# A graph layer with gather, matmul and scatter-add: the final wait moved to SyncE, the last pair of sums split, the spare rows left unfilled

## What was changed

SyncE loads the source indices ahead of the destination indices; the 768 KB DMA that wrote the spare rows is gone, and so is the wait for it. GpSimd no longer waits for the last adds; SyncE does. TensorE multiplies the first tile of the last pair between the two halves of the last tile's products, and orders the rest by high part first and low part last. VectorE stores the last sum, ScalarE the one before it.

```diff
@@ SyncE
+            sp.dma_start(src_i[:, :], src_cols).then_inc(src_loaded, 16)
             sp.dma_start(dst_i[:, :], dst_cols).then_inc(dst_loaded, 16)
-            sp.dma_start(src_i[:, :], src_cols).then_inc(src_loaded, 16)
...
-            sp.dma_start(out[N:N + 3 * P, :], x[0:3 * P, :]).then_inc(spare_filled, 16)
...
                 for j in range(COPY_SLOTS):
                     copy(n, j)
+            sp.wait_ge(scattered, 16 * TILES)
@@ GpSimd
-                    pool.wait_ge(spare_filled, 16)
...
-                    pool.wait_ge(ring_filled, t + 1)
+                    if t == TILES - 1:
+                        pool.wait_ge(last_filled, 1)
+                    else:
+                        pool.wait_ge(ring_filled, t + 1)
...
-            pool.wait_ge(scattered, 16 * TILES)
@@ VectorE
+            dve.wait_ge(agg_done, TILES)
+            nc.vector.tensor_copy(ring[:, (TILES - 1) % RING, :], agg_ps[1][:, :]).then_inc(last_filled, 1)
@@ ScalarE
                     store_sum(s - 3, 1, True)
+                    if s == TILES - 1:
+                        store_sum(s - 2, 0, True)
...
-                if triple:
+                if triple and s < TILES - 1:
                     store_sum(s - 2, 0, True)
...
-            for s in range(RING + 3 + XS * rounds, TILES + 2):
+            for s in range(RING + 3 + XS * rounds, TILES + 1):
                 step(s, s % XS, again=True)
+            act.wait_ge(scattered, 16 * (TILES - RING))
+            store_sum(TILES - 2, 0, True)
@@ TensorE
+            def first_half_of_last_pair(t):
+
+                pe.wait_ge(same_ready, t + 1)
+                pe.wait_ge(ring_filled, t)
+                pe.wait_ge(mlo_ready, t + 1)
+                nc.tensor.matmul(agg_ps[0][:, :], same[:, 0, :], m_hi[:, 0, :], start=True, stop=False)
+                nc.tensor.matmul(agg_ps[0][:, :], same[:, 0, :], m_lo[:, 0, :], start=False, stop=False)
+
+            def second_half_of_last_pair(t):
+
+                pe.wait_ge(same_ready, t + 2)
+                pe.wait_ge(mhi_ready, t + 2)
+                nc.tensor.matmul(agg_ps[0][:, :], same[:, 1, :], m_hi[:, 1, :], start=False, stop=False)
+                nc.tensor.matmul(agg_ps[1][:, :], same[:, 2, :], m_hi[:, 1, :], start=True, stop=False)
+                pe.wait_ge(mlo_ready, t + 2)
+                nc.tensor.matmul(agg_ps[0][:, :], same[:, 1, :], m_lo[:, 1, :], start=False, stop=True
+                                 ).then_inc(agg_done, 1)
+                nc.tensor.matmul(agg_ps[1][:, :], same[:, 2, :], m_lo[:, 1, :], start=False, stop=True
+                                 ).then_inc(agg_done, 1)
...
+            last_sum_of_triple(TILES - 5)
+            products(TILES - 1, 1, (0,))
+            first_half_of_last_pair(TILES - 2)
+            products(TILES - 1, 1, (1,))
+            second_half_of_last_pair(TILES - 2)
```

More of the change, by code:

```diff
@@ L112, in gnn_message_passing_kernel @@
         bias_loaded = sem("bias_loaded")
-        spare_filled = sem("spare_filled")
         copied = [sem(f"copied{j}") for j in range(COPY_SLOTS)]
@@ L145, in gnn_message_passing_kernel @@
         ring_filled = sem("ring_filled")
+        last_filled = sem("last_filled")
         def place(t, b):
@@ L636, in _ @@
                     step(s + d, (3 + d) % XS, pair=d % 2 == 1)
-            for s in range(3 + XS * rounds, TILES + 1):
-                in_triples = FIRST3 < s < TILES
-                step(s, s % XS, pair=s % 2 == 0 and (s <= FIRST3 or s == TILES),
+            for s in range(3 + XS * rounds, TILES - 1):
+                in_triples = FIRST3 < s
+                step(s, s % XS, pair=s % 2 == 0 and s <= FIRST3,
                      triple=in_triples and s > FIRST3 + 2 and (s - FIRST3) % 3 == 0,
                      rest=in_triples and s > FIRST3 + 3 and (s - FIRST3) % 3 == 1)
+            last_sum_of_triple(TILES - 5)
[3 more added lines that the diff above has]
+            second_half_of_last_pair(TILES - 2)
 def kernel(x, src, dst, L0_gnn_W, L0_gnn_b):
```

## The computation

```python
h = jnp.maximum(_layernorm(x, axis=-1), 0.0)
x_i = h[src]; x_j = h[dst]
m = jax.nn.relu(jnp.concatenate([x_i, x_j], axis=1) @ W.T + b)
return x + jax.ops.segment_sum(m, src, num_segments=50000)
```

## The kernel as it stood

| what | before |
|---|---|
| time, median of 3 runs | 754.32 us (753.96 to 754.37) |
| time of the profiled execution | 750.99 us |
| its span | 749.3 us |
| PE busy | 720.2 us (96%) |
| DVE / ACT / POOL busy | 592.4 / 470.8 / 365.2 us |
| chain that ended last | PE 96%, issue 2% |
| 13 to 22 us: granted clock, DMA | 0.74, 381 GB/s |
| 22 to 30 us: granted clock, DMA | 0.50, 376 GB/s |

### Its profile

The page is one execution under the profiler, slowest core; times in us unless marked ns, Lnnn a source line. Parts: engine busy times, 40 slices in busy tenths (PEclk is TensorE's granted clock), DMA queues, the critical chain, the costliest instruction groups (busy, mean ns, idle before and its releaser), DMA issues.

```text
span 749.3 us, 13064 instructions
## 1 busy us (share of the span) xinstructions
PE 720.2 (96%) x3508; PEld 590.7 (79%) x3508; DVE 592.4 (79%) x1994; ACT 470.8 (63%) x892; POOL 365.2 (49%) x305
## 2 busy tenths in 40 slices
PE   5699999999999999999999999999999999999992
PEld 4578888888888888888888888888888888888881
DVE  2688878878878888888888888888888788777861
ACT  2576576666666757657666666675765766666640
POOL 7433232222322323223157776767677777677622
PEclk9699999999999999999999999999999999999997
DMA  8999999999999999999967878787878787878735
GB/s 257 393 373 389 364 362 354 353 386 362 350 369 346 368 361 358 357 357 378 366 110 137 138 142 147 133 147 140 145 136 145 136 142 142 149 134 132 109 39 68
DMA packets 36401, 183.14 MB, mean 244 GB/s; under 512 B 7306, under 2 KB 7502, under 8 KB 33720
## 3 DMA queue, kind: packets, MB, share of 16 engines
q0 software_dynamic: 29792, 77.00, 49.7%
q1 hardware_dynamic: 6192, 105.65, 36.9%
q10 hardware_dynamic: 392, 0.20, 0.1%
HBM read 157.23 MB, written 128.88 MB: 382 GB/s over the span
## 4 chain that ended last, share of the span: by engine, by line
PE 96%; issue 2%; ACT 1%; POOL 1%; DVE 0%; ACTq 0%; POOLq 0%
PE z_ps L569 25%; PE z_ps L571 24%; PE z_ps L570 24%; PE ht_ps L553 11%; PE agg_ps L578 5%; PE agg_ps L579 5%; PE ht_ps L625 1%; POOL out L225 0%; ACT ht_hi L439 0%; ACT m_hi L467 0%; ACT xg L455 0%; DVE m_lo L347 0%; DVE zb L304 0%; DVE ht_lo L296 0%; ACT xg L446 0%
## 5 line engine op out<-in xcount | busy, mean ns | idle before, releaser
L569 PE MATMUL z_ps<-w_hi,ht_hi 128*128 128x512 f32 x784 | 319.2, 407 | 10.2 <-issue 9.2
L571 PE MATMUL z_ps<-w_hi,ht_lo 128*128 128x512 f32 x784 | 311.0, 397 | 0.0
L570 PE MATMUL z_ps<-w_lo,ht_hi 128*128 128x512 f32 x784 | 310.8, 396 | 0.0
L439 ACT CAST ht_hi<-ht_ps 128x512 fp32r<-128x512 f32 x196 | 105.6, 591 | 224.5 <-PE ht_ps L553 187.1
L208 POOL DMA_INDIRECT xg<-x,src_i x98 | 103.4, 1055 | 240.3 <-PE ht_ps L553 225.1
L225 POOL DMA_INDIRECT out<-ring,add_i x98 | 157.8, 1610 | 105.7 <-DMA out<-ring,add_i 52.1
L569 PEld LDWEIGHTS z_ps<-w_hi,ht_hi 128*128 128x128 f32 x784 | 148.0, 189 | 43.7 <-issue 10.9
L571 PEld LDWEIGHTS z_ps<-w_hi,ht_lo 128*128 128x128 f32 x784 | 147.6, 188 | 36.1
L570 PEld LDWEIGHTS z_ps<-w_lo,ht_hi 128*128 128x128 f32 x784 | 148.3, 189 | 31.5
L296 DVE TENSOR_TENSOR ht_lo<-ht_ps,ht_hi 128x512 fp32r<-128x512 f32 x196 | 126.1, 684 | 12.9 <-issue 12.3
L455 ACT ACTIVATE xg<-xg,rstd 128x512 f32<-128x512 f32 x196 | 131.4, 724 | 2.7 <-DVE rstd L290 2.6
(11 more groups left out here) (41 smaller groups left out, 426.4 us busy)
## 6 DMA issues: line engine op xcount, KB each, us to landing
out<-x SPq DMA_DIRECT2D x125, 800.0 KB, 8.2
ring<-w_t SPq DMA_DIRECT2D x4, 512.0 KB
xg<-x,src_i POOLq DMA_INDIRECT x98
xg<-x,dst_i POOLq DMA_INDIRECT x98
out<-ring,add_i POOLq DMA_INDIRECT x98
row_lanes<-src_rows ACTq DMA_DIRECT2D x49, 4.0 KB
out<-x SPq DMA_DIRECT2D x1, 768.0 KB
bias_bc<-bias SPq DMA_DIRECT2D x1, 256.0 KB
```

The costliest lines, as they stand in the source:

```text
L439: nc.scalar.copy(ht_hi[:, b, s, :], ht_ps[b][s][:, :]).then_inc(hi_ready, 1)
L569: nc.tensor.matmul(z_ps[b][:, :], hi, w_hi[:, c, :], start=(c == 0), stop=False)
L570: nc.tensor.matmul(z_ps[b][:, :], hi, w_lo[:, c, :], start=False, stop=False)
L571: last = nc.tensor.matmul(z_ps[b][:, :], lo, w_hi[:, c, :], start=False, stop=(c == K - 1))
```

## A guess before measuring

PE is busy without a gap from about 31 us, so only time before its stream settles or after its last product counts. 754.3 - 0.4 - 1.3 - 0.2 - 1.2 = 751.2 us, range 748.4 to 753.8.

## On the chip

New time over old: 0.9969, so close to no change.

The changed kernel took 752.08 us (median of 7 runs, 751.66 to 752.99), the kernel before 754.37 us beside it: ratio 0.9969, 95% interval 0.9958 to 0.9981. That is about 2.3 us less (1.4 to 3.2 by the interval).

The account below looks back on a forecast made before the run.

Parts of the forecast that it names:

- The closing: Kernel's end: with SyncE waiting, GpSimd's own closing work overlaps the last adds' landing of up to 3 us; 1.2 us saved.
- The split of the last pair: Kernel's end: first store waits for one matmul, not four, saving 0.70 us; two moved matmuls cost 0.46; net 0.24 us.
- The fill: Kernel's start: without the 768 KB DMA, about 2.0 us of transfer, ScalarE's 8.04 us wait shortens by 1.3 us.
- The way to the other side: Start and end: sooner copies lengthen ScalarE's wait by 2 us, closing stays fixed, 0.46 us added; near 756 us; slower 0.09.
- The index order: Kernel's start: loading src_i first saves the other load's issue before GpSimd's first gather, about 0.42 us.

## Review

### Why the prediction was right in its total and wrong in two of its parts

The main cause of the gain is the wait for the last adds, moved from GpSimd to SyncE: with that alone the kernel took 752.84 us against 754.29 (ratio 0.9975, interval 0.9959 to 0.9990), and with that alone undone the changed kernel rose from 752.08 to 753.91 us. The forecast was 751.2 us with a range of 748.4 to 753.8; the measured 752.08 lies 0.9 us above it. The forecast added up four terms, and they fared very differently. Its premise that TensorE works without a gap from 31 us on nearly holds: before the change it stood idle for 1.4 us of the 702.6 us from there to the end of its last product.

- **The closing, forecast at 1.2 us: mechanism right, size low.** The forecast said that GpSimd's own closing work would overlap the landing of the last adds. The trace names that work: an instruction DRAIN in GpSimd's queue of 3.33 us, which before the change began only when the last add had landed. With SyncE waiting, the drain is in the queue early, and the span ends 5.8 us after GpSimd's last descriptor work (the issuing of the last add) in place of 7.4: 1.6 us, and 1.5 to 1.9 us in the times of the runs that moved this wait alone, one way or the other. It did not bring the whole landing time, 3.6 us from the end of the last descriptor work at 741.93 us to the last landing at 745.52 us before the change, because the drain still ends 1.9 us after SyncE has seen the last add land, and remains the end of the chain. The Trainium skill, "Perfetto Trace Analysis", section on SWDGE DMA instructions, says that the profile ends such an instruction when its descriptors are written, not when the data has moved; the trace agrees, with 3.6 us between the two for the last add.
- **The split of the last pair, forecast at 0.24 us net: right by the trace.** Counted from the last bias add, GpSimd's add of tile 96 comes 0.76 us sooner (0.70 was forecast), and the two matmuls moved into the last products cost 0.44 us (0.46). Alone it measured 753.41 us for 754.29, an interval from 0.3 to 2.0 us that holds the 0.3 us of the trace.
- **The fill, the 768 KB DMA that is gone, forecast at 1.3 us: this step failed.** The forecast said that ScalarE's long wait at the start was something small queued behind bulk transfers, and would shorten by part of the fill's 2.0 us. With the fill alone left out the kernel took 754.08 us against 754.29 (ratio 0.9982 to 1.0007), and with the fill left out, the index order changed and the pair split, the three gained at most 1.06 us together. The wait does hang on what is issued early, as the forecast guessed, but not on the fill in particular: without the fill it was 11.51 us, with the copies held back it stayed at 13.69 us, and with fill, copies and the gathers of tiles 3 to 7 all held back it vanished for the first tile, and the kernel took 746.67 us against 754.46. That something small queues behind bulk transfers is not shown: in that last kernel ScalarE began without a wait while the DMA engines' busy share was 0.97, from 13 to 16 us. The way to the other side that the forecast named, copies issued sooner that lengthen the wait by 2 us, did not show either: without the fill the ratio is at most 1.0007.
- **The index order, source indices loaded first, forecast at 0.42 us: not found in the time.** The first gather does start 0.51 us sooner, but ScalarE's wait stands behind it, and it was 14.17 us in that profile. Order, missing fill and split together, without SyncE's wait, gave a ratio of 0.9996 (0.9986 to 1.0005), at most 1.06 us, where the forecast had 1.9 for the three.
- **What hid this.** The forecast took the start's wait, ScalarE's for the first transposes, from one profiled execution, whose 8.04 us was the shortest that any profile with the early gathers of tiles 3 to 7 showed (11.51 to 14.17 us in six others); that execution's 750.99 us lay 3.4 us under its kernel's median of 754.37. Read naively, the two profiles would even say that the change costs 2 us.

That the total came out so near is in part luck: the missing 1.7 us of the start were partly made up by the closing, 0.4 us more than forecast, and by a measured gain that is a little larger than the 1.9 us which the traces account for. The difference, 0.4 us, lies within the interval and is not explained by a run.

### What to carry to other kernels

Here it paid to let an engine that has nothing to close wait for the last transfers, since the engine that issued them has a long drain of its own (3.33 us); look for the drain in the rows of the block's end, since no busy time shows it. Before a term is built on a wait at the start, hold the profiled execution's time against the median of the timed ones, and ask how the wait varies. To shorten a wait at a crowded start, test by holding back groups of transfers which of them sustain it, and do not take it for granted that it is the one that stands first.

### What the runs showed of the hardware that was not expected

- **A wait for a matmul that is long done.** In the start of every profile with the early gathers, the first tile's transposes are shown as executed 6 to 13 us before ScalarE, whose next work needs only them, begins: 14.23 to 21.56 us before the change, 18.70 to 27.41 us after it, 17.75 to 26.91 us with the copies held. With fill, copies and the gathers of tiles 3 to 7 held back ScalarE starts at 13.45 us, while the transposes that began at 12.76 us still run. Before the change, tile 1's transposes start at 32.98 us and ScalarE at 33.62, with the DMA engines' share at 1.03 from 30 to 36 us. The trace also records when the semaphore that ScalarE waits for was raised: at 21.54 us before the change and at 27.39 us after it, 0.02 us ahead of ScalarE's start. So the signal is late, and not ScalarE's answer to it. In the seven profiles with the wait no packet of the queues that load instructions is listed from 9 to 40 us, which speaks against code loading. What delays the first signal is open. The Trainium skill, "Perfetto Trace Analysis", section on Tensor Engine instructions, says that the profile estimates the end of a matmul and that the release goes out only when PSUM, the memory that a matmul writes, has acknowledged the writes; the trace agrees in so far as the signal comes up to 13 us behind the shown ends, and does not tell which of the steps in between is late.
- **The clock after it.** Before the change TensorE stood idle from 14.23 to 22.93 us, and its granted clock was at 0.50 (1.2 GHz) from 22 to 30 us; where the wait was gone it was at 1.00 (2.4 GHz) through the same stretch. The kernel without the wait took 7.8 us less in all, over three times what the whole change brought.
- **GpSimd's drain can overlap the landing only in part.** It took 3.33 us in each of the six kernels in which GpSimd waited for the last landing before it; entered during the adds, in the two kernels in which SyncE waited, it ended about 5.5 us after GpSimd's last descriptor work, 1.9 us after SyncE had seen the last landing.
